# A graph network's layer edge: order of three transfers, and place of two subtractions in the last layer

## The diff under test

At the layer edge the store of the source scores is issued in front of W2's load, and their spread and the mask's load directly behind it; z's four quarters come last. Before, W2's load came first, then z, then store, spread and mask. In steps of the last layer that have both the mix and the output, VectorE makes low halves 2 and 3 around the second half of the mix's addition: before, the order was addition 0, addition 1, low 2, statistics 0, close, low 3; it is now addition 0, low 2, addition 1, low 3, statistics 0, close. All other steps keep their order.

```diff
-            def spread_sj(u):
+            def store_sj(u):
 
                 sp.wait_ge(sj_blocks_done, u - 1)
                 sp.dma_start(sj_parts, sj_blocks[:, :]).then_inc(sj_stored, 16)
+
+            def spread_sj(u, stored=False):
+
+                if not stored:
+                    store_sj(u)
                 if not (isinstance(u, int) and u == 2):
                     hold(sp, neg_scores_done, u)
                 hold(sp, sj_stored, 16 * (u - 1))
...
                 if last_of is not None:
+                    store_sj(t + 4)
                     load_w2(last_of + 1)
+                    spread_sj(t + 4, stored=True)
+                    load_mask(t + 4)
                 if mix:
                     load_zt(t + 2)
-                if dots:
+                if dots and last_of is None:
                     spread_sj(t + 4)
-                if dots and known:
-                    load_mask(t + 4)
+                    if known:
+                        load_mask(t + 4)
...
                 if mix:
                     add_mix(t + 2, 0)
+                    if not out:
+                        add_mix(t + 2, 1)
+                low(2)
+                if mix and out:
                     add_mix(t + 2, 1)
-                low(2)
+                    low(3)
                 if mix:
                     statistics1(t + 2, 0)
                 if close:
                     aggregate2(t - 1)
-                low(3)
+                if not (mix and out):
+                    low(3)
                 if mix:
                     statistics1(t + 2, 1)
```

## The program it belongs to

```python
for l in range(3):
    si = x @ attn_w[l, :d]
    sj = x @ attn_w[l, d:]
    scores = si[:, :, None] + sj[:, None, :] + attn_b[l]
    scores = jnp.where(scores >= 0, scores, 0.2 * scores)
    scores = jnp.where(mask, scores, -jnp.inf)
    attn = jax.nn.softmax(scores, axis=-1)
    agg = jnp.einsum('bij,bjd->bid', attn, x)
    h = layernorm(x + agg, g1[l], beta1[l])
    ff = jax.nn.gelu(h @ W1[l] + b1[l], approximate=False) @ W2[l] + b2[l]
    x = layernorm(h + ff, g2[l], beta2[l])
y = _layernorm(x_in + x)
```

## Baseline

| what | value |
|---|---|
| time, median of 3 runs (range) | 1233.29 us (1232.47 to 1234.65) |
| profiled execution: its own time, and its span | 1233.54 us, 1231.8 us |
| PE busy | 1187.8 us, 96% |
| VectorE (DVE) busy | 1057.4 us, 86% |
| ScalarE (ACT) busy | 1074.1 us, 87% |
| GpSimd (POOL) busy | 794.3 us, 64% |
| chain that ended last | PE 67%, DMA 9%, DVE 7%, issue 6%, POOL 5% |

### One profiled run, no edit

One profiled execution on the slowest core, in us unless ns is written; L12 is line 12 of the kernel. 1 busy time (PEld: TensorE's weight loads), 2 busy tenths in 40 slices (PEclk: granted clock), 3 DMA queues, 4 the chain that ended last, 5 costly groups with the idle time before them and its releaser, 6 DMA issues.

```text
span 1231.8 us, 27395 instructions
## 1 busy us (share of the span) xinstructions
PE 1187.8 (96%) x7697; PEld 1081.7 (88%) x7697; DVE 1057.4 (86%) x2990; ACT 1074.1 (87%) x1917; POOL 794.3 (64%) x645
## 2 busy tenths in 40 slices
PE   2889999999999999999999999999999999999997
PEld 2679999999999998999999999998899888898896
DVE  7878888988888888888888888887899999999747
ACT  4769999999999989999999999998999988998863
POOL 3567777776645535654565355445578887888896
PEclk9989999999999999999999999999999999999999
DMA  6464342233222344222232122144323333333421
GB/s 207 160 207 144 129 150 82 94 96 104 74 69 68 104 146 148 95 82 87 86 100 72 69 71 68 52 138 138 104 87 103 113 98 115 103 100 109 134 87 52
DMA packets 120464, 130.72 MB, mean 106 GB/s; under 512 B 13992, under 2 KB 98636, under 8 KB 120396
## 3 DMA queue, kind: packets, MB, share of 16 engines
q1 hardware_dynamic: 118652, 127.55, 32.6%
q10 hardware_dynamic: 1744, 2.36, 0.6%
HBM read 83.51 MB, written 46.37 MB: 105 GB/s over the span
## 4 chain that ended last, share of the span: by engine, by line
PE 67%; DMA 9%; DVE 7%; issue 6%; POOL 5%; ACT 3%; SPq 3%; POOLq 0%; DVEq 0%; ACTq 0%
PE ps_hid L1510 20%; PE ps_mlp L1562 11%; PE ps_mlp L1558 11%; PE ps_mlp L1557 11%; PE ps_hid L1514 10%; DMA blocked<-masks 4%; PE ps_mix L1442 4%; DMA sj_parts<-sj_blocks 3%; POOL w_raw L668 2%; SPq L444 2%; PE ps_scores L1464 1%; POOL scratch L632 1%; DMA z_parts<-res 1%; DVE dot_junk L970 1%; DVE neg_scores L1031 1%
## 5 line engine op out<-in xcount | busy, mean ns | idle before, releaser
L1557 PE MATMUL ps_mlp<-w_hi,act_hi 128*128 128x256 f32 x1528 | 378.0, 285 | 0.0
L1558 PE MATMUL ps_mlp<-w_lo,act_hi 128*128 128x256 f32 x1528 | 374.7, 283 | 0.0
L1153 DVE TENSOR_TENSOR act_lo<-ps_hid,act_hi 128x512 fp32r<-128x512 f32 x384 | 262.8, 684 | 108.6 <-ACT act_hi L872 107.7
L869 ACT ACTIVATE ps_hid<-ps_hid,cols 128x512 f32<-128x512 f32 x384 | 253.8, 661 | 59.2 <-PE ps_hid L1514 43.5
L1558 PEld LDWEIGHTS ps_mlp<-w_lo,act_hi 128*128 128x128 f32 x1528 | 293.0, 192 | 1.8
L1557 PEld LDWEIGHTS ps_mlp<-w_hi,act_hi 128*128 128x128 f32 x1528 | 292.6, 191 | 1.8
L345 POOL TENSOR_TENSOR X<-X,g_rows 128x1024 f32 (+1 forms) x46 | 114.1, 2480 | 218.1 <-ACT X L818 218.1
L1510 PE MATMUL ps_hid<-ht_hi,w_hi 128*128 128x512 f32 x764 | 241.2, 397 | 10.1 <-DVE act_lo L1153 10.1
L872 ACT ACTIVATE act_hi<-ps_hid 128x512 fp32r<-128x512 f32 x384 | 230.0, 599 | 12.1
L1514 PE MATMUL ps_hid<-ht_lo,w_hi 128*128 128x512 f32 x764 | 237.7, 392 | 0.9 <-DVE ht_lo L1145 0.9
L1510 PE MATMUL ps_hid<-ht_hi,w_lo 128*128 128x512 f32 x764 | 237.9, 393 | 0.0
(11 more groups left out here) (112 smaller groups left out, 1906.6 us busy)
## 6 DMA issues: line engine op xcount, KB each, us to landing
z_parts<-res SPq DMA_DIRECT2D x47, 512.0 KB, 2.6
zt_raw<-z_parts SPq DMA_DIRECT2D x188, 128.0 KB, 2.8
sj_rows<-sj_parts SPq DMA_DIRECT2D x46, 256.0 KB, 5.3
blocked<-masks SPq DMA_DIRECT2D x32, 256.0 KB, 5.5
w_raw<-in_x_dram SPq DMA_DIRECT2D x16, 512.0 KB, 6.1
out_dram<-w_raw SPq DMA_DIRECT2D x15, 512.0 KB, 3.2
w_raw<-in_L_gnn_W_dram SPq DMA_DIRECT2D x4, 1024.0 KB, 8.5
X<-in_x_dram SPq DMA_DIRECT2D x4, 1024.0 KB, 7.3
```

What stands on the lines that cost most here:

```text
L869: act.activation(ps_hid[c % 3][:, :], ps_hid[c % 3][:, :], ACT.Gelu, bias=col(b1_cols, u, c)).then_inc(gelu_done, 1)
L1153: dve.tensor_tensor(act_lo[:, c, :], ps_hid[c % 3][:, :], act_hi[:, c, :].bitcast(F32), ALU.subtract).then_inc(act_lo_done, 1)
L1557: pe.matmul(dst, act_hi[:, c, tok], w2_hi[:, c, :], start=(c == 0), stop=False)
L1558: pe.matmul(dst, act_hi[:, c, tok], w2_lo[:, c, :], start=False, stop=False)
```

## Measured

Change in run time: -0.15%.

The kernel took 1231.22 us (median of 20 runs) against 1232.97 us for the kernel before, timed beside it (20 runs): a ratio of 0.9985 with a 95% interval of 0.9978 to 0.9992. The gain is real and small, 0.15%, about 1.8 us. (One run of each kernel was disturbed and is left out of the ratio.)

A forecast was written before the change was run, and what follows sets the result against it. The prediction took TensorE to bound the kernel where the change acts. From 1233.3 us it subtracted 3.0 for the layer edges and 0.2 for the last layer, giving 1230.1; it predicted 1230.2 us, 8 in 10 between 1228.6 and 1231.8.

The forecast's parts named there:

- each edge costs 1.5 us and both come back in full: Steps around the two layer edges: waits there cost 1.5 us each, and the whole 3.0 us was expected back.
- spread and mask land in time behind W2, near 452 us, and z near 454: Layer edge: spread and mask land near 452, two microseconds before VectorE asks; z lands near 454 and is read at 461.
- the last layer's new order saves 0.2 us: Last layer: of 4.5 us lost by TensorE only 1.6 are waits for low halves; 0.2 us allowed as saving.
- the loop over the mask: Last layer: mask closes a loop over VectorE, GpSimd, output's store and transfer queue; VectorE waited 5.4 us in 8 steps.
- the order can't speed up the later steps, where the mask paces: Last layer: the order of low halves doesn't touch the mask's loop, so TensorE will wait elsewhere; 0.2 us allowed.
- The rival named in the forecast: Spread and mask land as late as now, VectorE idles for ScalarE at low half 3: 1233.5 us; no separate chance given.
- The likelier verdict, faster by over 0.2%: Whole kernel: faster by over 0.2% was given chance 0.63, within 0.2% 0.33, slower 0.04.

## Review

### Why the prediction was partly right

The main cause of the measured outcome is a sum of two: the new order at the layer edges gives back 3.0 us, and the new order in the last layer takes 1.6 us of it away in the first three steps with mix and output, because it puts two of the mix's four additions behind low half 2. (Low half c is VectorE's subtraction that frees the buffer of hidden block c; it can't start before ScalarE has made high half c.) VectorE then stands idle for about 0.6 us ahead of low half 2, low half 4 starts 3.56 us after it in place of 2.77, and TensorE's block 7, which needs that buffer, comes late: each of these three steps took 24.85 us in place of 24.31. With the edges changed alone the kernel took 1228.87 us against 1231.54; with the last layer's order changed alone it took 1233.70; with both, and the idle time filled with 0.75 us of statistics from behind low half 2, 1228.65.

- **That each edge costs 1.5 us and both come back in full**: right. The stretch with both edges took 440.56 us before and 437.55 after, 3.01 us less, and with the edges changed alone the median was 2.67 us lower. The reason given was right as well: the scores' store was 16 KB behind W2's 2 MB and the quarters of z and landed after 7.7 us; in front of them, it landed after 1.9.
- **That spread and mask land in time behind W2, near 452 us, and z near 454**: right. The spread landed at 452.0, the mask at 453.1, and VectorE asked at 455.4. The quarters of z were issued behind them, from 443.99 on, and took 8.9 us each (median), so the last landed near 454.5 (an estimate from these two); ScalarE read z at 459.6 without waiting.
- **That the last layer's new order saves 0.2 us**: this is the step that failed, in its sign. It measured +1.6 us. The forecast took the loop over the mask as the pace of the whole last layer. It is a limit only later: the first three steps with mix and output ran at 24.31 us before, TensorE's own pace, and VectorE's longest wait for the mask in them (0.31 us) held nothing up. There nothing hides a low half 4 that comes late enough for TensorE to wait, and after the change the steps took 24.85 us each. The old order had additions to do while ScalarE made high half 2; the new one has too few, and does the others behind it.
- **That the order can't speed up the later steps, where the mask paces**: the time bears it out, 199.36 us before and 199.37 after in eight steps, but the agreement to a hundredth is luck and the reason is not the one given. With the edges changed alone these steps took 198.77 us, with the last layer's order changed alone 198.79. After the change VectorE waited for the mask in 3 steps only; in six of the eight the string from high half 2 to block 7 set the pace, at 24.82 to 24.85 us a step, where the eight averaged 24.92 before (199.36 / 8). The two limits lie so close together that one hides the other.
- **The rival named in the forecast**, VectorE asking early for low half 3 and standing idle for ScalarE, was half of the mechanism that struck, one block earlier: VectorE stood idle ahead of low half 2. The other half, transfers that land as late as before, did not come. Its price was taken for a case in which the edges gain nothing, so it had no term in the sum.
- **The time**: 1230.2 us forecast with 1228.6 to 1231.8, 1231.22 measured. The likelier verdict, faster by over 0.2%, did not come: 0.15% was measured. The last layer's term was off by 1.8 us. That the time still fell into the range is owed to the range's width of 3.2 us, not to a right step; the kernel before, timed beside it, also took 1232.97 us, 0.3 less than the 1233.3 from which the sum started.

The Trainium skill, in "Perfetto Trace Analysis", section "Optimizing Tensor Performance", asks that matmul groups rotate through PSUM banks so that emptying one overlaps the next group's matmuls. The trace agrees and shows the limit of it: with three buffers in rotation, block 7 waits for the emptying of block 4, and of the 0.79 us by which low half 4 came later after low half 2, 0.54 us reached the step.

### What to carry to other kernels

A small transfer on which others hang belongs in front of a large one in the same queue (here 1.9 us to landing in place of 7.7); what can wait goes last. On an engine that works in program order, an operation moved forward runs no earlier than its input: look at what arrives when, and leave enough other work in front of it. What is moved behind it lengthens the string that hangs on that input, and idle time on an engine that isn't the bottleneck can be the sign of it. A wait seen in some steps doesn't pace the others: read the length of each step, and cost a change in the steps that have no slack.

### What the runs showed of the hardware

The start of the kernel differs between executions by more than the change is worth: the stretch up to the transposes of group step 18 took 436.11 to 437.88 us in the six profiled ones. Windows of 36 us near the start, first of the kernel before, then of the kernel after (stretch, length, busy time and instructions of TensorE, of its weight loads, of VectorE, ScalarE and GpSimd, granted clock, DMA share, GB/s):

```profile
64.00:100.00 36.00, 31.58 (x191) 28.02 (x190) 28.27 (x83) 27.53 (x49) 21.85 (x21) 0.91 0.57 191
```

```profile
64.00:100.00 36.00, 30.47 (x173) 26.71 (x173) 27.58 (x82) 26.42 (x47) 20.61 (x21) 0.86 0.56 183
```

The mean granted clock was 0.91 in the one and 0.86 in the other. In both TensorE had waited twice for a low half (1.79 and 2.63 us in the one, 2.66 and 2.87 in the other), and around these waits pairs of matmuls took about 1.06 us in place of 0.62, as at the lower of the engine's two levels, 1.2 GHz, in place of 2.4 (from 84 to 88 us the granted clock was 0.79 in the one and 0.55 in the other). At the transposes ahead of this stretch the kernel after was 1.4 us ahead (62.56 for 63.99), at those near its end 0.7 us behind (97.22 for 96.54). So the shift of 0.7 us that the two traces show ahead of the first edge arises here; of these 2.1 us the longer waits are 1.1, and the rest is left for the clock (an estimate by difference). Why the low halves came later is not shown.

Steps in the middle of the kernel in which TensorE doesn't wait, by contrast, took 24.30 to 24.34 us in all six executions, so step lengths resolve what total times of some ten runs cannot. Steps with waits for the mask don't repeat so well: the eight later steps of the last layer took 198.2 us with the idle time filled and 199.4 after the change.
